# Adapter's norm in two VectorE operations, two norms on ScalarE, queries and keys in eight transfers, and new orders of the work

## What was changed

- The adapter's norm was two VectorE operations (subtract the mean, multiply by the reciprocal deviation), then a product with the weight and a sum with the row on GpSimd. It is now two VectorE operations for each half of the rows: (x - mean) * weight, then times the deviation, plus the row.
- The block's first and second norm were VectorE operations. They are now ScalarE activations with a scale and a bias; GpSimd computes the bias, minus mean times deviation.
- The scratch has three rows for each query or key column, in the order in which the scores want them: high, high, low and high, low, high. A store of a high part writes its row twice. Each of queries and keys takes two stores and two loads, eight transfers in all, against four stores and twelve loads.
- The maxima are split in high and low parts before they are transposed, and go to the query tile in two transfers for each group of four pairs, not four.
- All orders are new.

```diff
-ACT_A = ["relu", "ev0", "ev1", "hi", "qhi0", "qhi1", "khi0", "khi1", "v"]
+ACT_A = ["relu", "n2", "n3", "ev0", "ev1", "hi", "qhi0", "qhi1", "khi0", "khi1", "v"]
 ACT_T = [f"exp{p}" for p in range(NP)]
-ACT_C = ["ev0", "ev1", "hi"] + [f"gelu{m}" for m in range(FT)]
+ACT_C = ["n0", "n1", "ev0", "ev1", "hi"] + [f"gelu{m}" for m in range(FT)]
 ACT_D = ["sq0", "sq1", "ev0", "ev1", "hi", "gelu0", "gelu1", "gelu2", "gelu3", "qt0", "qt1"]
-DVE_A = ["x0", "st0", "st1", "ag0", "ag1", "n0", "n1", "st2", "st3", "ag2", "ag3", "n2", "n3",
+DVE_A = ["x0", "st0", "st1", "ag0", "ag1", "n0", "n1", "p0", "p1", "st2", "st3", "ag2", "ag3",
          "qlo0", "qlo1", "klo0", "klo1"]
 DVE_S = [f"max{p}" for p in range(NP)]
-DVE_M = [f"{part}{n}" for n in range(NG) for part in ("hi", "lo")]
+DVE_M = [f"{part}{n}" for n in range(NG) for part in ("hi", "lo", "t")]
 DVE_O = ["tr0", "rec0", "norm0", "back0", "tr1", "rec1", "norm1", "back1"]
-DVE_C = ["gate1", "st0", "st1", "ag0", "ag1", "n0", "n1", "gate2"]
+DVE_C = ["gate1", "st0", "st1", "ag0", "ag1", "gate2"]
 DVE_D = ["h0", "h1", "amax0", "step0", "inv0", "back0", "ra0", "rb0",
          "h2", "h3", "amax1", "step1", "inv1", "back1", "ra1", "rb1", "y0", "y1"]
-POOL_A = ["xbu", "ve0", "rs0", "w2", "x1", "xr", "ve1", "rs1", "lo"]
-POOL_C = ["x2", "xr", "ve", "rs", "lo", "x3"]
+POOL_A = ["xbu", "ve0", "rs0", "xr", "ve1", "nm1", "rs1", "nb1", "lo"]
+POOL_C = ["x2", "xr", "ve", "nm", "rs", "nb", "lo", "x3"]
...
   "full": {
     "SP": """
-        C.tc B.m0 A.load A.qs B.m1 A.ks D.y0 A.ql A.kl D.y1""".split(),
+        C.tc A.load B.m0 A.qs B.m1 A.ks D.y0 A.ql A.kl D.y1""".split(),
     "PE": """
-        A.down B.s0 C.proj A.up B.s1 D.u0 B.s2 D.u1 C.ht B.s3 D.u2 B.m0 C.f0 B.s4 C.f1 C.f2 A.ht C.f3 B.s5 D.u3 B.t0 B.s6 A.q D.qt0 B.s7 B.t1 A.k B.m1 B.t2 B.o0 A.v B.t3 C.g0 B.o1 B.t4 D.y0 D.qt1 C.g1 B.t5 C.g2 B.t6 C.g3 B.t7 D.y1 B.o2 B.o3 C.xt""".split(),
+        A.down B.s0 C.proj B.s1 A.up D.u0 B.s2 D.u1 C.ht D.u2 B.s3 C.f0 B.m0 C.f1 B.s4 C.f2 A.ht C.f3 B.s5 D.u3 B.t0 B.s6 A.q B.s7 D.qt0 B.t1 A.k D.y0 B.m1 B.t2 B.o0 A.v B.t3 C.g0 B.t4 C.g1 B.t5 B.o1 C.g2 B.t6 D.qt1 C.g3 B.t7 B.o2 D.y1 B.o3 C.xt""".split(),
     "ACT": """
-        A.down D.u0 D.u1 C.ht D.u2 C.f0 C.f1 C.f2 A.ht C.f3 D.u3 B.t0 A.q B.t1 A.k B.t2 D.qt0 B.t3 B.t4 D.qt1 B.t5 A.v B.t6 B.t7 C.xt""".split(),
+        A.down D.u0 C.lnb D.u1 C.ht D.u2 C.f0 A.lnb C.f1 C.f2 A.ht C.f3 D.u3 B.t0 A.q D.qt0 B.t1 A.k B.t2 A.v B.t3 B.t4 B.t5 B.t6 D.qt1 B.t7 C.xt""".split(),
     "DVE": """
-        B.s0 C.proj A.up B.s1 C.ln A.lna D.u0 C.lnb B.s2 D.u1 B.s3 A.ln B.m0 A.lnb B.s4 D.quant0 D.u2 B.s5 B.s6 D.u3 B.s7 A.q B.m1 A.k D.quant1 D.y0 B.o1 A.cur C.g3 D.y1 B.o3""".split(),
+        B.s0 C.proj B.s1 C.ln A.up D.u0 A.lna B.s2 D.u1 A.lng A.ln B.s3 B.p0 B.m0 D.quant0 B.s4 D.u2 B.s5 B.s6 D.u3 B.s7 B.p1 A.q B.m1 A.k D.quant1 D.y0 B.o1 C.g3 D.y1 A.cur B.o3""".split(),
     "POOL": """
-        A.down C.proj A.up C.ln A.lna C.ht A.ln A.ht C.g3 C.xt""".split(),
+        A.down C.proj C.ln A.up C.ht A.lna A.ln A.ht C.g3 C.xt""".split(),
...
     "PE": """
-        C.proj D.u0 D.u1 C.ht D.u2 C.f0 C.f1 C.f2 C.f3 D.u3 C.g0 C.g1 D.qt0 C.g2 D.y0 D.qt1 C.g3 D.y1 C.xt""".split(),
+        C.proj D.u0 D.u1 C.ht D.u2 D.u3 C.f0 C.f1 D.qt0 C.f2 C.f3 D.y0 D.qt1 C.g0 C.g1 C.g2 C.g3 D.y1 C.xt""".split(),
     "ACT": """
-        D.u0 D.u1 C.ht D.u2 C.f0 C.f1 C.f2 C.f3 D.u3 D.qt0 D.qt1 C.xt""".split(),
+        D.u0 D.u1 C.lnb D.u2 C.ht D.u3 C.f0 C.f1 D.qt0 C.f2 C.f3 D.qt1 C.xt""".split(),
     "DVE": """
-        C.proj C.ln D.u0 C.lnb D.u1 D.quant0 D.u2 D.u3 D.quant1 D.y0 C.g3 D.y1""".split(),
+        C.proj C.ln D.u0 D.u1 D.quant0 D.u2 D.u3 D.quant1 D.y0 C.g3 D.y1""".split(),
...
+            def store_part(w, rows, part, stored):
+
+                dst = qk_scratch[w, :, rows, :]
+                src = part[:, :, :].rearrange("p a b -> p (a b)").unsqueeze(1).to_broadcast([P, dst.shape[1], 2 * L])
+                sp.dma_start(dst, src.bitcast(F32)).then_inc(stored, 16)
+
+            def load_heads(dst, w, par, arrived):
+
+                for half in range(2):
+                    sp.dma_start(dst[64 * half:64 * half + KQ, par, :, :].rearrange("p (j c) n -> p j (c n)", j=4).bitcast(F32),
+                                 qk_scratch[w, 64 * half:64 * half + 64].rearrange("(j d) r n -> (d r) j n", j=4)).then_inc(arrived, 16)
+
             def turn(t, par, slices):
                 a, b, c = t, t - 1, t - 2
 
@@ -436,40 +449,34 @@
                 upcoming, gated, stored = index(t + 1), index(t - 2), index(t - 3)
                 value = lambda v: v if isinstance(v, int) else sp.to_reg(v)
                 xT_used, x_read, x_used = value(at(PE_A, "up", a)), value(at(POOL_A, "xr", a)), value(at(DVE_A, "x0", a))
+                residual_made = value(at(POOL_C, "xr", c - 1))
                 for stage, what, n in slices:
-                    if (stage, what) in (("A", "qs"), ("A", "ks")):
-
-                        for name, parts, outs, w in (("q", (q_hi, q_lo), (qh_out, ql_out), 0), ("k", (k_hi, k_lo), (kh_out, kl_out), 2)):
-                            if name != what[0]:
-                                continue
-                            sp.wait_ge(act_a, at(ACT_A, f"{name}hi1", a))
-                            sp.dma_start(qk_scratch[w], parts[0][:, :, :].rearrange("p a b -> p (a b)").bitcast(F32)).then_inc(outs[0], 16)
-                            sp.wait_ge(dve_a, at(DVE_A, f"{name}lo1", a))
-                            sp.dma_start(qk_scratch[w + 1], parts[1][:, :, :].rearrange("p a b -> p (a b)").bitcast(F32)).then_inc(outs[1], 16)
-                    elif (stage, what) in (("A", "ql"), ("A", "kl")):
-
-                        for name, outs, dst, srcs, arrived in (("q", (qh_out, ql_out), Qp, (0, 0, 1), qp_in),
-                                                               ("k", (kh_out, kl_out), Kp, (2, 3, 2), kp_in)):
-                            if name != what[0]:
-                                continue
-                            sp.wait_ge(outs[0], 16 * a + 16)
-                            sp.wait_ge(outs[1], 16 * a + 16)
-                            if not isinstance(a, int) or a >= 2:
-
-                                sp.wait_ge(pe_t, at(PE_T, f"t{NP - 1}", a - 2))
-                            for half in range(2):
-                                for r, w in enumerate(srcs):
-                                    sp.dma_start(
-                                        dst[64 * half + DH * r:64 * half + DH * (r + 1), par, :, :].rearrange("d (j c) n -> d j (c n)", j=4).bitcast(F32),
-                                        qk_scratch[w, 64 * half:64 * half + 64, :].rearrange("(j d) n -> d j n", j=4)).then_inc(arrived, 16)
+                    if (stage, what) == ("A", "qs"):
+                        sp.wait_ge(act_a, at(ACT_A, "qhi1", a))
+                        store_part(0, slice(0, 2), q_hi, qh_out)
+                        sp.wait_ge(dve_a, at(DVE_A, "qlo1", a))
+                        store_part(0, slice(2, 3), q_lo, ql_out)
...
+                    elif (stage, what) == ("A", "ql"):
+                        sp.wait_ge(qh_out, 16 * a + 16)
+                        sp.wait_ge(ql_out, 16 * a + 16)
+                        past(sp, pe_t, PE_T, f"t{NP - 1}", a, 2)
+                        load_heads(Qp, 0, par, qp_in)
...
-                        sp.wait_ge(dve_m, at(DVE_M, f"lo{n}", b))
+                        sp.wait_ge(dve_m, at(DVE_M, f"t{n}", b))
                         for half in range(2):
-                            for row, part in ((KQ, m_hi), (KQ + 1, m_lo)):
-                                src = part[2 * GP * half:2 * GP * (half + 1), n % 2, :]
-                                sp.dma_start(Qp[64 * half + row:64 * half + row + 1, 1 - par, GP * n:GP * (n + 1), :].bitcast(F32),
-                                             src.bitcast(F32)).then_inc(mx_in[n], 16)
+                            sp.dma_start(Qp[64 * half + KQ:64 * half + KM, 1 - par, GP * n:GP * (n + 1), :].rearrange("p g n -> p (g n)").bitcast(F32),
+                                         mt[4 * GP * half:4 * GP * (half + 1), n % 2, :].bitcast(F32)).then_inc(mx_in[n], 16)
...
-                    pe.wait_ge(dve_s, at(DVE_S, f"max{GP * (n + 1) - 1}", b))
-                    pe.transpose(bank[0][0:4 * GP, 0:P], nmax[:, n % 2].rearrange("p a g r -> p (a g r)"), ident).then_inc(pe_m, 1)
+                    pe.wait_ge(dve_m, at(DVE_M, f"lo{n}", b))
+                    pe.transpose(bank[0][0:8 * GP, 0:P], parts[:, n % 2].rearrange("p h a g r -> p (h a g r)").bitcast(F32), ident).then_inc(pe_m, 1)
...
+                def normalise(buf, rs, sem_):
+                    for r in range(RT):
+                        act.activation(buf[:, r, :], buf[:, r, :], ACT.Identity, scale=rs[:, 1, r:r + 1], bias=rs[:, 3, r:r + 1]).then_inc(sem_, 1)
+
+                def a_n1():
+                    act.wait_ge(pool_a, at(POOL_A, "nb1", a))
+                    normalise(x0, rsA, act_a)
+
```

(140 more changed lines are left out.)

16 lines of the change are left out of this document (4 added, 12 removed).

## What the kernel has to compute

```python
# adapter: weights of its own for each sequence
down = relu(einsum('bld,bnd->bln', x, Wd + dWd) + bd)
x = x + einsum('bln,bdn->bld', down, Wu + dWu) + bu
# norm with a row from the condition
out = (x - mean) * rsqrt(var + 1e-5) * weight + bias
out = out + tanh(convInfo @ lin_w.T + lin_b)[:, None, :]
x = out * weight + bias
# transformer block
h = layernorm(x) * g1 + b1
q, k, v = split(h @ W_qkv.T + b_qkv)            # 16 heads of 16
x = x + (softmax(q @ k.T / sqrt(16)) @ v @ W_o.T + b_o) * a1
h = layernorm(x) * g2 + b2
x = x + (gelu_tanh(h @ W_f1.T + b_f1) @ W_f2.T + b_f2) * a2
# gated block, 8-bit activations and ternary weights
h = x * (scale * rsqrt(mean(x * x) + 1e-6))
val, gate = split(h @ up_w.T)
y = quantised(val * gelu(gate)) @ ternary(down_w).T + x
```

## Where the time went without the edit

| what | value |
| --- | --- |
| three runs | 1055.93, 1059.45, 1067.63 us, median 1059.45 |
| profiled execution | 1056.1 us, its span 1053.4 us |
| busy share of the span: PE, DVE, ACT, POOL | 84%, 55%, 46%, 26% |
| DMA engines | 37.6% busy, 95 GB/s |
| mean granted TensorE clock | 0.904 |
| one full turn (first output store to the next) | 56.6 us |
| chain that ended last, by engine | PE 54%, DVE 14%, DMA 12%, issue 10%, SPq 6% |

### Its profile

How to read it: one execution, slowest core, us unless ns; L and a number is a source line. 1 busy time by engine, 2 the same in 40 slices (tenths; PEclk the granted TensorE clock), 3 DMA queues, 4 the chain that set the end, 5 groups by cost and what they waited for, 6 DMA issues and landing times.

```text
span 1053.4 us, 17593 instructions
## 1 busy us (share of the span) xinstructions
PE 888.7 (84%) x5852; PEld 654.0 (62%) x5852; DVE 584.5 (55%) x1063; ACT 480.7 (46%) x734; POOL 272.9 (26%) x300
## 2 busy tenths in 40 slices
PE   7633566899897989898989989898989899989986
PEld 4113345576675758576767667575767677767674
DVE  1212566475746656473747575564747475746443
ACT  0113133446463736363644636263635555555551
POOL 3003304240405041322314040504133142411210
PEclk9656577989999989898999999899989999999997
DMA  9995451515152432515161515225251615060000
GB/s 356 393 348 139 142 116 41 116 41 105 39 115 37 109 59 81 85 61 106 41 125 41 105 28 119 40 87 80 81 85 47 119 42 126 12 116 2 27 11 10
DMA packets 51900, 100.86 MB, mean 96 GB/s; under 512 B 8224, under 2 KB 17824, under 8 KB 49136
## 3 DMA queue, kind: packets, MB, share of 16 engines
q1 hardware_dynamic: 51840, 100.18, 37.6%
HBM read 74.38 MB, written 25.25 MB: 95 GB/s over the span
## 4 chain that ended last, share of the span: by engine, by line
PE 54%; DVE 14%; DMA 12%; issue 10%; SPq 6%; POOL 2%; ACT 1%; DVEq 1%; POOLq 0%; ACTq 0%
PE bank L501 20%; DMA Kp<-qk_scratch 8%; PE bank L706 5%; SPq L462 5%; PE bank L678 4%; PE pair_s L632 4%; PE pair_t L501 4%; PE pair_s L667 4%; PE pair_t L653 4%; DVE nmax L1110 3%; DMA hyp<-in_hyper 3%; DVE xc L1072 2%; PE bank L581 2%; PE bank L751 2%; DVE hd L1178 2%
## 5 line engine op out<-in xcount | busy, mean ns | idle before, releaser
L1110 DVE TENSOR_REDUCE nmax<-pair_s 128x4 f32<-128x1024 f32 x128 | 156.4, 1222 | 122.3 <-PE pair_s L632 98.9
L848 ACT ACTIVATE Pr<-pair_t 128x1024 f32<-128x1024 f32 x128 | 131.2, 1025 | 117.7 <-PE pair_t L653 117.5
L706 PE MATMUL bank<-wf,G 128*128 128x256 f32 x512 | 126.5, 391 | 0.0
L632 PE MATMUL pair_s<-Kp,Qp 48*128 48x256 f32 x512 | 68.9, 350 | 65.4 <-DMA Kp<-qk_scratch 41.4
L501 PE MATMUL bank<-wup_hi,hD_hi 128*128 128x512 f32 x256 | 110.8, 433 | 6.9 <-POOL hD_lo L1303 3.2
L1331 POOL TENSOR_TENSOR x<-x,xcr 128x512 f32<-128x512 f32 x16 | 20.5, 1280 | 360.5 <-DVE x L1168 360.5
L706 PEld LDWEIGHTS bank<-wf,G 128*128 128x128 f32 x512 | 92.8, 191 | 17.0 <-issue 0.8
L501 PE MATMUL bank<-wup_lo,hD_hi 128*128 128x512 f32 x256 | 103.0, 403 | 0.0
L501 PE MATMUL bank<-wup_hi,hD_lo 128*128 128x512 f32 x256 | 103.0, 402 | 0.0
L632 PEld LDWEIGHTS pair_s<-Kp,Qp 48*128 48x128 f32 x512 | 42.7, 205 | 96.5 <-issue 59.0
L892 ACT ACT_TABLE_LOAD x30 | 38.5, 1283 | 104.3 <-PE bank L501 104.1
(11 more groups left out here) (170 smaller groups left out, 1922.7 us busy)
## 6 DMA issues: line engine op xcount, KB each, us to landing
hyp<-in_hyper SPq DMA_DIRECT2D x16, 1024.0 KB, 10.2
Qp<-qk_scratch SPq DMA_DIRECT2D x96, 128.0 KB, 4.2
Kp<-qk_scratch SPq DMA_DIRECT2D x96, 128.0 KB, 6.7
tC<-rows_scratch SPq DMA_DIRECT2D x16, 384.0 KB, 5.8
cur_scratch<-gen SPq DMA_DIRECT2D x16, 256.0 KB, 10.1
xT_t<-in_xT SPq DMA_DIRECT2D x16, 256.0 KB, 4.0
x_t<-in_x SPq DMA_DIRECT2D x16, 256.0 KB, 4.2
cur<-cur_scratch SPq DMA_DIRECT2D x32, 128.0 KB, 2.7
```

Source lines behind the costliest of these rows:

```text
L632: mm = pe.matmul(pair_s[:, half, r * L:(r + 1) * L], Qp[lo:lo + KQ, 1 - par, p, r * P:(r + 1) * P], Kp[lo:lo + KQ, 1 - par, p, :], start=T ...
L706: mm = pe.matmul(bank[5][:, r * D:(r + 1) * D], G[:, k, r * P:(r + 1) * P], wf2[:, k, :], start=k == 0, stop=k == FT - 1)
L848: act.activation(Pr[:, p % 4, :, :].rearrange("p a n -> p (a n)"), pair_t[:, :, :].rearrange("p a n -> p (a n)"), ACT.Exp, scale=DH ** -0. ...
L1110: dve.tensor_reduce(nmax[:, n % 2, :, p % GP, :], pair_s[:, :, :].rearrange("p a (r n) -> p a r n", r=RT), AX.X, ALU.max, negate=True).the ...
```

## Expected

TensorE was taken to bound the repeated turn, its largest pause the wait for queries and keys. 41.4 us less about 6 that stay, plus 3 from the first turns, is 38; 1059.5 - 38 gives 1021 us, range 1000 to 1046.

## Timing with the edit

Faster: a run takes 7.1% less time than it did.

| | before | after |
| --- | --- | --- |
| median | 1060.43 us (4 runs) | 985.52 us (4 runs) |
| lowest, highest | 1055.93, 1067.63 us | 983.56, 990.46 us |
| ratio | | 0.9295, 95% interval 0.923 to 0.936 |
| profiled execution, its span | 1056.1, 1053.4 us | 987.14, 985.4 us |
| mean granted TensorE clock | 0.904 | 0.929 |

A forecast was written before the change was run, and what follows sets the result against it.

The forecast's parts named there:

- The bound: Repeated turn: TensorE busy 51.5 of 57 us; largest idle piece is first scores' wait for queries and keys, 41.4 us.
- The failed step: First scores' wait for queries and keys: 41.4 us over the kernel, of which about 6 stay.
- the sum: Whole kernel: 41.4 us less about 6 that stay, plus 3 from the first turns, is 38 us; gives 1021.
- A second step that was too small: First turn: the adapter's chain is bare, 2 to 4 us may return; 3 counted from the first turns.
- The stores that write half a megabyte more: Broadcast stores, 512 KB for each high part: some 2 us more if that doubles a store's 2.0 us.
- Issue time and transfer count: SyncE's loads: four instead of twelve, about 1.8 us of issue against 2.67 + 2.71; last issued some 3.6 us earlier.
- Norms off the path: Steady turns: VectorE loses four norm operations, GpSimd two, ScalarE gains four; none of the three bounds there.
- The rival for a slower kernel: Turns: larger transfers land some 3 us later, or TensorE waits for ScalarE's norms; 1100 us; chance of slower 0.06.

## Looking back

### Why the forecast had the direction right and the size wrong

**The bound was named rightly.** The forecast said that TensorE sets the turn and that its largest pause is the wait for queries and keys at the first scores. The runs bear it out: with nothing changed but SyncE's order, the loads ahead of the wait for the first output half, the kernel before went from 1053.65 to 999.73 us, ratio 0.951. The late start of the loads is the main cause of the measured 0.930. They had stood in one in-order queue behind a store that waited for data, and were issued 5.3 us after the key store. In that run they follow it by 0.6 us. In the kernel after, where TensorE's new order makes the output half ready sooner, they follow it by 3.2 us.

**The failed step: the clock was left out of the sum.** The forecast counted 41.4 us of waiting for the keys, let 6 stay and took the matmuls' durations as fixed. The waiting fell as counted, from 41.4 to 5.3 us over the kernel. But in the eleven middle turns TensorE's busy time fell too, by 17.4 us (569.4 to 552.0), with the same matmuls. In the turn that was looked at, the pause of 3.4 us was followed by 3.6 us at a granted clock of 0.55, and the projection, next in order, ran at a median of 634 ns instead of 379. Seven useless matmuls that filled the pause and left the data's arrival where it was took the kernel from 1056.10 to 1040.20 us. So a wait that looked like 3.35 us a turn cost about 4.6: that is what the change of SyncE's order alone took off each of the eleven turns (627.7 to 576.8 us in all). The Trainium skill, "TensorE: Matmul & The Clock Gate", section "HAM oscillation — how this bites in real kernels", describes this pattern: a wait for data in each round lets the clock fall, so that each round starts at the lower clock. By that rule, the trace agrees: 0.55 behind the pause, and 1.00 over the eleven turns once the pause was filled or removed. The row needed for it, the projection's mean of 562 ns against 391 for a matmul of the same shape elsewhere, stood in the page of before.

**What else the sum lacked.** The forecast gave nothing to other waits of TensorE. In the eleven middle turns those for the rows of the second norm (9.2 us) went away, and those for the maxima grew by 4.5 (6.5 to 11.0). The 9.2 us stayed when only SyncE's order was changed and were gone also with the later norms back on VectorE, so the new orders of the other engines removed them and not the move to ScalarE. Together with the keys this is the idle time that fell by 37.6 us there. The 37.6 of idle and 17.4 of busy time in those turns and 13.1 outside them are the 68 us between the two profiled spans; the medians lie 75 us apart.

**A second step that was too small: the turns at the ends.** Three microseconds were counted for the first turn, by the adapter's shorter norm, and nothing for the last turns. The first turn became 1.9 us shorter (27.9 to 26.1). The second to fourth turns gave 6.0 and the last stretch 5.9. In the last stretch the change of SyncE's order alone gave more (164.2 to 155.3 us), so there the late loads are enough to account for it: a wait of 4.1 us for the keys and slower matmuls behind it. In the second to fourth turns it gave 0.8 us, and with the four stores and twelve loads, or with the later norms on VectorE, put back in the kernel after, those three turns stay at 156.7 and 156.9 us. Whether the new orders or the adapter's shorter norm gave the 6.0 us was not tried.

**The stores that write half a megabyte more.** The forecast allowed two microseconds for them. A store of 512 KB landed in 2.8 us where one of 256 KB took 2.0, so 0.8 us more, and it did not set the start of the loads: they were issued right behind the output half, which came 2.6 us after the key store (502.77 against 500.20).

**Issue time and transfer count.** The forecast gave part of the earlier arrival to four loads instead of twelve (0.8 + 0.87 us of issue against 2.67 + 2.71). Alone in the kernel before, the eight transfers did give 1023.01 us, ratio 0.973. But this gain and that of the order are the same pause, not a sum: with the new orders and the four stores and twelve loads put back, the kernel took 986.30 us against 985.52.

**Norms off the path** held, though the count behind it was short. VectorE lost four norm operations but took on two for the adapter and one more for each group of maxima, and GpSimd lost two large ones and took on four small ones. VectorE's busy time in the eleven turns fell from 382.3 to 362.0 us. With both later norms back on VectorE the kernel after took 989.14 us. With the same norm one place earlier in the list, ahead of the split maxima, it took 1007.39, as TensorE then waited 17.2 us for them. So the place of one operation can lose part of what the orders gain.

**The rival for a slower kernel** (larger transfers landing later, or TensorE waiting for ScalarE's norms) did not occur. The loads of 384 KB did take longer to land, 9.4 us from issue against 6.7 for those of 128 KB, but they were issued early enough: in the kernel after the keys are waited for once, in the second turn (5.3 us), and no wait for a norm on ScalarE exceeds 2.1 us in sum outside the first turn.

**What stays open.** The change of SyncE's order alone ends at a profiled span of 995.1 us and the whole change at 985.4. Of these 9.7 us, 4.0 lie in the eleven middle turns and 8.7 ahead of them, less 3.0 given back at the end. Part of it is the start of the second turn, which varied from 98.8 to 101.3 us among variants of the kernel before with the same work up to there. The adapter's norm, the maxima split ahead of their transposition and the other orders were not separated. Nor was the kernel after run with the output half put back late in TensorE's order.

### What to carry to other kernels

A pause of the matmul engine can cost its own length and then, as here, slower matmuls behind it: compare the mean of a group that stands behind the pause with another group of the same shape, and add the difference times the count. In a queue that issues in order, ask of every entry what it waits for and who stands behind it; moving one store behind the loads gave here what fewer and larger transfers could not add to. When an operation is moved to another engine or place, look at what it now stands ahead of before blaming the engine.

### What was not expected of the hardware

With the pause on the keys gone, another one shows. Every second turn of the kernel after is longer, 53.5 to 55.8 us against 50.5, from the second pass of the loop over pairs of turns on. It begins where the loop goes back, with VectorE idle for 3.64 us that the trace ascribes to nothing it shows, while the scores for it had been ready since 567.73:

```profile
567.23 0.50 PE L640 MATMUL pair_s<-Kp,Qp 48*128 48x256 f32 x4
...
571.52 1.22 DVE L1134 TENSOR_REDUCE nmax<-pair_s 128x4 f32<-128x1024 f32 x1 [3.64 <-issue]
...
572.80 0.50 PE L640 MATMUL pair_s<-Kp,Qp 48*128 48x256 f32 x4 [2.78 <-DVE nmax L1134]
```

The 2.2 us right behind TensorE's pause run at a granted clock of 0.63, and the four microseconds behind those at 0.78, so this pause too costs twice:

```profile
572.80:575.00 2.20, 2.20 (x9) 1.70 (x9) 1.96 (x3) 0.00 (x0) 1.31 (x2) 0.63 0.00 0
575.00:579.00 4.00, 4.00 (x17) 2.97 (x15) 2.54 (x9) 1.42 (x2) 3.19 (x7) 0.78 0.01 2
```

Four turns at some 4.3 us more are 17 us of the 985. The same idle time of VectorE stands at the same four passes in the kernel before (5.4 to 6.0 us, part of it under the wait for the keys) and in the one with SyncE's order changed alone (2.7 to 3.1 us). In the latter those turns are only about 1.1 us longer than most others, 53 against 52. In the old order TensorE had the adapter's second product to work on ahead of the scores that wait for VectorE; the new order has it behind them. That this exposes the pause is read from the two orders, and no run put that product back. That the loop's jump is the cause of VectorE's pause is a guess from where it stands; no run unrolled the loop.
